# A gated convolution block on eight cores: four of five engine lists laid out anew, GpSimd with 8 and 10 adds in the middle batches, 89 clock-keeping matmuls instead of 151

## The chip, the cores and the metric

The kernel runs on the 8 cores of one Trainium2 chip. Each core takes 8 of the 64 images, with no exchange between cores. The time is that of the device in microseconds (us), for the slowest core.

## What is computed

Cut to what matters (x is 64 x 256 x 56 x 56, float32):

```python
HIDDEN, PIXELS, CUT = 196, 3136, 1568
v = group_norm(x, groups=32)                 # no affine part
y = mean(v, axis=channels)                   # 64 x 3136
y = relu(y @ W1.T)                           # 64 x 196
y = sigmoid(y @ W2.T)                        # 64 x 3136, the gates
idx = argsort(abs(y), axis=1)[:, :CUT]       # the smaller half of an image's gates
y[rows, idx] = 0
out = x + y.reshape(64, 1, 56, 56)           # the same gate for all 256 channels
```

The smaller half is to be zeroed exactly, ties by position. The kernel finds the median gate of an image by a search in ten steps.

## The kernel before

**Tiling.** The 8 images of a core are handled in 4 batches of 2: (0, 1), (2, 3), (4, 5), (6, 7). An image is 256 channels by 3136 pixels, on 128 partitions with two channels each, 3.2 MB; six fit into SBUF (`xs`). Images 6 and 7 are loaded into the places of images 0 and 1, when these have been stored. An image is loaded in halves of the pixels and by channel, so in four pieces of 784 KB. It is stored in parts of one to four eighths (`STORE_ENDS`).

**One image.** TensorE sums the channels of a group (`sums`, S), ScalarE adds along the rows (R), TensorE makes the means (`pilot`, M0, and `means`, M) and the variance (V), between which ScalarE squares the image (Q) and keeps the results (U0, U, V); GpSimd makes the coefficients (B); TensorE then makes the normalised mean of each pixel (`to_pixels`, X), ScalarE keeps it (K). For images 0 and 1 VectorE does the squares' part (BN, DV).

**One batch.** TensorE multiplies by W1 (`first_layer`, L1), ScalarE copies (A), TensorE adds the parts (`hidden_units`, H), ScalarE applies the relu (E), TensorE multiplies by W2 (`second_layer`, L2, in four groups), ScalarE applies the sigmoid (Z). Then two things run side by side. VectorE searches: ten steps of a count over the gates (C), whose sums TensorE spreads over the partitions (`totals`, T), and a narrowing of the candidate (ND). And the gates are split into three bfloat16 terms, with ScalarE (D) and GpSimd (D, two additions, the second behind ScalarE's second term). At the end VectorE counts the ties, forms the masked gates out of the sum of the split (CT, which waits for the second addition) and applies the tie mask (MK).

**The adds.** A batch has 16 pieces (i = 0 to 15, eight of each image). For each TensorE spreads the masked gates over the partitions (`spread`, SP) into one of three banks of PSUM, and either VectorE adds them to the image (A), or ScalarE copies them to SBUF (G) into one of four buffers and GpSimd adds them (A). `ON_POOL` lists the pieces of each batch that GpSimd takes. A bank comes free when VectorE's add or ScalarE's copy of the piece three before is done, and TensorE waits for that in order:

```python
if former in on_pool[former_pair]:
    pe.wait_ge(copied, pooled + 1)
else:
    pe.wait_ge(added, by_vector + 1)
```

**Clock-keeping.** `keep_clock` (W, n) issues n matmuls of 128 x 512 whose result nobody reads.

```python
for _ in range(times):
    t.matmul(bank[:, :], before, before.unsqueeze(1).to_broadcast([P, 4, P]), start=True, stop=True)
```

**Order.** Each engine works off its own list of tasks, written out by hand, in order: an instruction that waits holds up all behind it on its engine. SyncE issues all loads and stores from one list and waits in that list for the adds of a part before it stores it. The engines' lists name tasks as (task, batch or image, first, end).

## Time and profile before

| | us |
|---|---|
| median of 3 runs (lowest, highest) | 191.98 (191.04, 192.24) |
| the profiled execution, its own time | 191.6 |
| its span on the slowest core (core 4) | 189.8 |
| spans of the eight cores | 182.0 to 189.8 |
| TensorE busy (matmuls) | 140.7, 74% |
| VectorE / ScalarE / GpSimd busy | 108.1 / 74.1 / 59.4 |
| bytes moved by a core's DMA | 56.8 MB, mean 299 GB/s |

A busy share of an engine is a mean over the whole span and says little here, where stages have different limits. The profile's slices cut the span into 40 parts of 4.745 us. In the rows PE is TensorE, DVE VectorE, ACT ScalarE, POOL GpSimd, SPq SyncE's queue of DMA issues; L488 is line 488 of the kernel.

### The profile page before, as it was taken

The page shows a single profiled execution, that of the slowest core. Times are in us where ns is not written, and L with a number is a line of the kernel's source. Part 1 is how long each engine was busy: PE and PEld are TensorE (multiplying, and loading weights), DVE is VectorE, ACT ScalarE, POOL GpSimd, SP SyncE. Part 2 cuts the span into 40 slices and gives each one's busy share as a digit, 9 for nine tenths or more (in the row PEclk, how much of TensorE's full clock was granted, in tenths as well). Part 3 has the DMA queues.
Part 4 walks back from the last instruction along what each step waited for, and adds up shares of the span by engine and source line. Part 5 has one row for each costly group of instructions (what it writes and reads, how often), then busy time and mean ns, then how long its engine had stood idle before and what let it go on. Part 6 is the DMA issues. An engine that isn't in the chain of part 4 may idle for free.

```text
span 189.8 us, 3333 instructions; the slowest of 8 cores (182.0 to 189.8 us)
## 1 busy us (share of the span) xinstructions
PE 140.7 (74%) x1271; PEld 61.7 (33%) x1271; DVE 108.1 (57%) x280; ACT 74.1 (39%) x173; POOL 59.4 (31%) x60
## 2 busy tenths in 40 slices
PE   0069999997997999999979995979999731147200
PEld 0023455742332526436335521353464110011000
DVE  0069494004668589406456687844686877889400
ACT  2001212014869478569637554747002540013200
POOL 6000011003003262005001068640203889729910
PEclk9999999999999889798797899985978965555555
DMA  6999999999999999995999999999941688089996
GB/s 187 252 296 334 353 339 305 355 311 334 329 338 324 336 328 324 387 367 130 247 301 400 220 267 309 325 390 355 342 173 64 273 342 339 1 348 370 349 384 241
DMA packets 13432, 56.80 MB, mean 299 GB/s; under 512 B 1108, under 2 KB 2644, under 8 KB 13284
## 3 DMA queue, kind: packets, MB, share of 16 engines
q1 hardware_dynamic: 13128, 56.30, 88.7%
q10 hardware_dynamic: 288, 0.29, 0.5%
q8 instruction: 10, 0.16, 0.3%
q14 instruction: 6, 0.05, 0.1%
HBM read 30.90 MB, written 25.69 MB: 298 GB/s over the span
## 4 chain that ended last, share of the span: by engine, by line
DMA 40%; PE 18%; SPq 15%; DVE 11%; POOL 5%; issue 3%; ACT 2%; POOLq 1%; ACTq 0%
DMA out<-xs 20%; DMA xs<-x 20%; SPq L249 11%; PE net_bank L488 4%; POOL xs L700 4%; DVE marks L774 4%; DVE xs L737 3%; PE stat_bank L381 3%; PE spread_ps L474 3%; PE net_bank L408 2%; PE sums_ps L332 2%; SPq L279 2%; PE net_bank L440 2%; PE count_bank L448 1%; SPq L259 1%
## 5 line engine op out<-in xcount | busy, mean ns | idle before, releaser
L488 PE MATMUL net_bank<-count_consts 128*128 128x512 f16 x145 | 42.6, 421 | 11.7 <-DMA count_consts<-count_table 11.1
L700 POOL TENSOR_TENSOR xs<-xs,gate_copy 128x784 f32<-128x784 f32 x22 | 40.4, 1853 | 31.4 <-ACT gate_copy L635 31.4
L737 DVE TENSOR_TENSOR xs<-xs,spread_ps 128x784 f32<-128x784 f32 x42 | 38.4, 967 | 8.0 <-PE spread_ps L474 7.7
L574 ACT ACTIVATE marks<-xs,small 128x1568 uint8<-128x1568 f32 x24 | 38.4, 1602 | 0.5
L774 DVE TENSOR_SCALAR_CACHE_REDUCE marks<-gates,count_consts 128x392 uint8<-128x392 f32 x40 | 24.8, 621 | 20.9 <-ACT gates L616 19.6
L332 PE MATMUL sums_ps<-xs,consts 128*32 128x392 f32 x256 | 28.9, 539 | 5.2 <-DMA xs<-x 4.9
L474 PE MATMUL spread_ps<-masks,count_consts 128*128 128x392 bf16 x64 | 20.7, 395 | 6.0 <-DVE xs L737 3.1
L488 PEld LDWEIGHTS net_bank<-count_consts 128*128 128x128 f16 x145 | 13.5, 109 | 28.6 <-DMA count_consts<-count_table 11.1
L748 DVE BATCH_NORM_STATS2 masks<-xs 128x6 f32<-128x392 f32 x32 | 15.2, 552 | 11.0 <-DMA count_consts<-count_table 11.0
L635 ACT COPY gate_copy<-spread_ps 128x392 f32<-128x392 f32 x22 | 10.4, 485 | 26.7 <-PE spread_ps L474 24.5
L779 DVE SCALAR_TENSOR_TENSOR count_consts<-count_bank,count_consts 128x16 int32<-128x16 f32 x40 | 7.0, 175 | 23.4 <-PE count_bank L448 23.4
L543 ACT ACTIVATE group_sums<-sums_ps 128x392 f32<-128x392 f32 x16 | 7.9, 493 | 26.7 <-PE sums_ps L332 26.7
L673 POOL TENSOR_SCALAR small<-small 128x1 f32<-128x1 f32 x6 | 1.8, 298 | 45.6 <-ACT small L585 45.6
L448 PE MATMUL count_bank<-count_consts,small 128*128 128x16 f16 x40 | 7.4, 186 | 10.6 <-DVE marks L774 10.5
L408 PE MATMUL net_bank<-w_sb,pixels 128*32 128x196 f32 (+1 forms) x224 | 14.2, 406 | 0.0
L676 POOL TENSOR_TENSOR small<-small,consts 128x1 f32<-128x1 f32 x8 | 5.2, 645 | 28.4 <-ACT small L582 27.9
L381 PE MATMUL stat_bank<-small,group_sums 128*128 128x4 f32 (+1 forms) x112 | 13.8, 248 | 0.0
L474 PEld LDWEIGHTS spread_ps<-masks,count_consts 128*128 128x128 bf16 x64 | 5.4, 104 | 24.7 <-DVE xs L737 17.3
L381 PEld LDWEIGHTS stat_bank<-small,group_sums 128*128 128x128 f32 (+1 forms) x112 | 13.0, 185 | 0.5
L440 PE MATMUL net_bank<-w_sb,hidden 128*32 128x392 f32 x128 | 12.6, 500 | 0.0
L448 PEld LDWEIGHTS count_bank<-count_consts,small 128*128 128x128 f16 x40 | 4.3, 106 | 19.7 <-DVE marks L774 18.0
L332 PEld LDWEIGHTS sums_ps<-xs,consts 128*32 128x32 f32 x256 | 5.8, 113 | 14.0 <-DMA xs<-x 8.6
(61 smaller groups left out, 109.9 us busy)
## 6 DMA issues: line engine op xcount, KB each, us to landing
xs<-x SPq DMA_DIRECT2D x32, 784.0 KB, 23.9
out<-xs SPq DMA_DIRECT2D x18, 784.0 KB, 14.2
out<-xs SPq DMA_DIRECT2D x5, 1568.0 KB, 6.3
w_sb<-w SPq DMA_DIRECT2D x1, 2352.0 KB, 27.7
out<-xs SPq DMA_DIRECT2D x5, 392.0 KB, 3.5
w_sb<-w SPq DMA_DIRECT2D x2, 784.0 KB, 29.5
out<-xs SPq DMA_DIRECT2D x1, 1176.0 KB, 6.1
w_sb<-w_rest SPq DMA_DIRECT2D x2, 392.0 KB, 29.8
```

The costliest lines, as they stand in the source:

```text
L249: sp.dma_start(xs[:, n % SLOTS, t2, cols], x_v[n, :, t2, cols]).then_inc(loaded[n % SLOTS][h][t2], 16)
L332: last = t.matmul(sums_ps[32 * q:32 * q + 32, b, 0:PIECE], channel_to_rows, xs[:, n % SLOTS, t2, lo:lo + PIECE], start=t2 == 0, stop=t2 == 1)
L381: last = t.matmul(pixel_ps[0:m, k * QUARTERS:(k + 1) * QUARTERS], group_sums[:, n % 2, lo:lo + m], coef, start=False, stop=k == CHUNKS - 1)
L408: last = t.matmul(parts_ps[32 * q:32 * q + 32, :], pixels[0:m, 2 * c:2 * c + 32], w1_sb[0:m, c, :], start=k == 0, stop=k == CHUNKS - 1)
L440: last = t.matmul(net_ps[32 * q:32 * q + 32, :], hidden[:, u, window:window + 2 * ROWS], w2_sb[:, u, half, q, :], start=c == 0, stop=c == 3)
L474: t.matmul(spread_ps[j % SPREADS][:, 0:PIECE], wide(terms[:, 2 * c + a:2 * c + a + 1], P), upper(masks[:, pair % 2, :]), start=True, stop= ...
L488: t.matmul(bank[:, :], before, before.unsqueeze(1).to_broadcast([P, 4, P]), start=True, stop=True)
L574: sc.activation(unread, xs[:, n % SLOTS, t2, h * CUT:(h + 1) * CUT], ACT.Square, bias=minus_shift[n % 2], accum_out=squares[n % 2][:, j:j ...
L700: nc.gpsimd.tensor_tensor(values, values, gate, ALU.add).then_inc(pool_added, 1)
L737: v.tensor_tensor(values, values, gate, ALU.add).then_inc(added, 1)
L748: return v.bn_stats(stats[:, j * 6:j * 6 + 6], xs[:, n % SLOTS, t2, lo:lo + PIECE])
L774: v.tensor_scalar(ties, gates[:], value[k], None, ALU.is_lt, ALU.add, accum_out=below).then_inc(counted, 1)
```

## The change

The lists of TensorE, ScalarE, GpSimd and VectorE are laid out anew; SyncE's list has the same tasks in the same order. GpSimd takes 8 adds of batch 1 instead of 5 and 10 of batch 2 instead of 9 (batches 0 and 3 as before), and the clock-keeping matmuls fall from 151 to 89. Of these, 123 before and 71 now stand ahead of the sums of the last piece of image 7; 28 and 9 between these and the first layer of batch 3; none and 9 (W 3 and W 6) behind that. No function is changed.

```diff
-ON_POOL = ((2, 4), (2, 6, 7, 10, 15), (2, 5, 7, 10, 11, 12, 13, 14, 15), (2, 5, 7, 10, 13, 15))
+ON_POOL = ((2, 4), (1, 3, 5, 7, 9, 11, 13, 15), (1, 3, 5, 7, 9, 10, 11, 13, 14, 15), (2, 5, 7, 10, 13, 15))
...
-                 (T, 2, 4), (W, 4), (M, 7), (W, 3), (T, 2, 5), (W, 6), (T, 2, 6), (W, 6), (T, 2, 7), (V, 7),
-                 (W, 3), (T, 2, 8), (W, 3), (X, 7, 0, 3), (T, 2, 9), (X, 7, 3, 7), (W, 2), (T, 2, 10),
+                 (X, 6, 0, 4), (T, 2, 4), (X, 6, 4, 7), (W, 2), (T, 2, 5), (W, 1), (M, 7),
+                 (W, 1), (T, 2, 6), (SP, 1, 9, 12), (T, 2, 7), (V, 7), (W, 3), (T, 2, 8),
+                 (SP, 1, 12, 13), (W, 1), (SP, 1, 13, 15), (W, 1), (T, 2, 9), (X, 7, 0, 7),
+                 (SP, 1, 15, 16), (T, 2, 10), (L1, 3, 0, 7), (SP, 2, 0, 1), (H, 3),
...
-                               (A, 2, 7), (A, 2, 10), (D, 3, 0), (A, 2, 11), (D, 3, 1), (A, 2, 12), (A, 2, 13),
+                               (A, 2, 10), (A, 2, 11), (A, 2, 13), (A, 2, 14),
+                               (A, 2, 15), (D, 3, 0), (D, 3, 1), (A, 3, 2),
```

TensorE between total 4 and total 8 of batch 2, that is behind the landing of image 7. L448 is a total, L488 clock-keeping, L359 the means, L315 the variance of image 7. Before:

```order
L448 MATMUL count_bank<-count_consts,small 128x16
L488 MATMUL net_bank<-count_consts 128x512 x4
L359 MATMUL stat_bank<-small,consts 32x1 x8
L488 MATMUL net_bank<-count_consts 128x512 x3
L448 MATMUL count_bank<-count_consts,small 128x16
L488 MATMUL net_bank<-count_consts 128x512 x6
L448 MATMUL count_bank<-count_consts,small 128x16
L488 MATMUL net_bank<-count_consts 128x512 x6
L448 MATMUL count_bank<-count_consts,small 128x16
L315 MATMUL stat_bank<-small,consts 32x4 x4
L488 MATMUL net_bank<-count_consts 128x512 x3
L448 MATMUL count_bank<-count_consts,small 128x16
```

The same place now, from the rest of the pixels of image 6 (L387) on. L454 is a total, L494 clock-keeping, L365 the means, L321 the variance, L480 a spread:

```order
L387 MATMUL stat_bank<-small,group_sums 128x4 x3
L494 MATMUL net_bank<-count_consts 128x512 x2
L454 MATMUL count_bank<-count_consts,small 128x16
L494 MATMUL net_bank<-count_consts 128x512
L365 MATMUL stat_bank<-small,consts 32x1 x8
L494 MATMUL net_bank<-count_consts 128x512
L454 MATMUL count_bank<-count_consts,small 128x16
L480 MATMUL spread_ps<-masks,count_consts 128x392 x3
L454 MATMUL count_bank<-count_consts,small 128x16
L321 MATMUL stat_bank<-small,consts 32x4 x4
L494 MATMUL net_bank<-count_consts 128x512 x3
L454 MATMUL count_bank<-count_consts,small 128x16
```

Between totals 4 and 8 there were 22 clock-keeping matmuls and are now 7, with three spreads of batch 1 (pieces 9 to 11) among them; four more spreads follow up to total 10.

GpSimd from its last add of batch 1 to the end. L700 is an add, L690 an addition of the split, L673 to L681 the coefficients of image 7. Before:

```order
L700 TENSOR_TENSOR xs<-xs,gate_copy 128x2x392
L673 TENSOR_SCALAR small<-small 128x1
L676 TENSOR_TENSOR small<-small,consts 128x1
L681 TENSOR_TENSOR small<-consts,small 128x4
L700 TENSOR_TENSOR xs<-xs,gate_copy 128x2x392 x4
L690 TENSOR_TENSOR masks<-gates,narrow 128x392
L700 TENSOR_TENSOR xs<-xs,gate_copy 128x2x392
L690 TENSOR_TENSOR masks<-masks,narrow 128x392
L700 TENSOR_TENSOR xs<-xs,gate_copy 128x2x392 x10
```

And now, with L715 an add and L705 an addition of the split, from the coefficients of image 7 on:

```order
L688 TENSOR_SCALAR small<-small 128x1
L691 TENSOR_TENSOR small<-small,consts 128x1
L696 TENSOR_TENSOR small<-consts,small 128x4
L715 TENSOR_TENSOR xs<-xs,gate_copy 128x2x392 x14
L705 TENSOR_TENSOR masks<-gates,narrow 128x392
L705 TENSOR_TENSOR masks<-masks,narrow 128x392
L715 TENSOR_TENSOR xs<-xs,gate_copy 128x2x392 x6
```

Of the 14 adds ahead of the two additions of batch 3's split, four are the last of batch 1 and ten are all of batch 2; before, four adds of batch 2 stood ahead of the first addition and five ahead of the second.

## Rows read from the trace of the kernel before

**Rows 1.** The cores: us from first to last instruction, mean granted TensorE clock

```profile
core 4: 189.8 us, clock 0.842
core 5: 182.8 us, clock 0.874
```

**Rows 2.** The page's 40 slices: TensorE clock in tenths, GB/s moved

```profile
PEclk9999999999999889798797899985978965555555
...
GB/s 187 252 296 334 353 339 305 355 311 334 329 338 324 336 328 324 387 367 130 247 301 400 220 267 309 325 390 355 342 173 64 273 342 339 1 348 370 349 384 241
```

**Rows 3.** The chain that ended last: start us, us, what

```profile
71.08 19.20 DMA out<-xs
...
93.91 19.40 DMA out<-xs
...
113.70 10.64 DMA xs<-x
```

**Rows 4.** TensorE's timeline: start us, us, what, count [idle before]

```profile
35.76 2.66 PE L408 MATMUL net_bank<-w_sb,pixels 16*32 16x196 f32 x56
...
96.45 0.87 PE L332 MATMUL sums_ps<-xs,consts 128*32 128x392 f32 x8 [1.38 <-DMA xs<-x]
...
124.38 0.87 PE L332 MATMUL sums_ps<-xs,consts 128*32 128x392 f32 x8 [1.47 <-DMA xs<-x]
...
131.60 2.22 PE L488 MATMUL net_bank<-count_consts 128*128 128x512 f16 x6
...
139.41 4.34 PE L408 MATMUL net_bank<-w_sb,pixels 16*32 16x196 f32 x56
...
145.10 0.35 PE L474 MATMUL spread_ps<-masks,count_consts 128*128 128x392 bf16 x1 [0.29 <-DVE xs L737]
...
169.50 0.51 PE L474 MATMUL spread_ps<-masks,count_consts 128*128 128x392 bf16 x1 [0.41 <-DVE xs L737]
```

**Rows 5.** VectorE's timeline: masks of batches 1 and 3, first count

```profile
107.20 0.57 DVE L808 TENSOR_TENSOR masks<-masks,marks 128x392 f32<-128x392 f32 x1
...
150.42 0.62 DVE L774 TENSOR_SCALAR_CACHE_REDUCE marks<-gates,count_consts 128x392 uint8<-128x392 f32 x1 [0.39 <-ACT gates L616]
...
164.92 0.62 DVE L797 SCALAR_TENSOR_TENSOR masks<-gates,count_consts,masks 128x392 f32<-128x392 f32 x1
...
167.31 0.57 DVE L808 TENSOR_TENSOR masks<-masks,marks 128x392 f32<-128x392 f32 x1
```

**Rows 6.** A stretch of core 4: busy us by engine, clock, DMA, GB/s

```profile
127.00:133.80 6.80, 6.80 (x38) 2.97 (x39) 2.29 (x9) 3.67 (x7) 0.00 (x0) 0.55 1.04 354
```

**Rows 7.** Two stretches of core 5, the same columns

```profile
121.50:134.06 12.56, 12.04 (x105) 6.76 (x102) 9.57 (x37) 6.66 (x16) 4.22 (x8) 1.00 1.03 375
134.06:136.80 2.74, 2.66 (x58) 1.61 (x56) 2.63 (x5) 0.01 (x1) 0.00 (x0) 1.00 1.01 351
```

**Rows 8.** GpSimd's timeline: a split of batch 0, then batches 2 and 3

```profile
45.91 0.94 POOL L690 TENSOR_TENSOR masks<-masks,narrow 128x392 f32<-128x392 f32 x1 [0.73 <-ACT narrow L624]
...
145.03 1.88 POOL L700 TENSOR_TENSOR xs<-xs,gate_copy 128x784 f32<-128x784 f32 x1 [8.06 <-ACT gate_copy L635]
...
156.97 0.93 POOL L690 TENSOR_TENSOR masks<-masks,narrow 128x392 f32<-128x392 f32 x1 [1.12 <-ACT narrow L624]
157.86 7.21 POOL L700 TENSOR_TENSOR xs<-xs,gate_copy 128x784 f32<-128x784 f32 x4
...
171.88 9.04 POOL L700 TENSOR_TENSOR xs<-xs,gate_copy 128x784 f32<-128x784 f32 x5 [0.29 <-ACT gate_copy L635]
```

**Rows 9.** SyncE's issues of stores: start us, us, count

```profile
91.43 3.29 SPq L259 DMA_DIRECT2D out<-xs  x4
...
165.19 17.43 SPq L259 DMA_DIRECT2D out<-xs  x11
```

**Rows 10.** DMA issued from 169.3 to 170.2: KB, us to landing

```profile
out<-xs SPq DMA_DIRECT2D x1, 392.0 KB, 3.2
```

**Rows 11.** Groups from 125 to 142: busy us, mean ns of one

```profile
L488 PE MATMUL net_bank<-count_consts 128*128 128x512 f16 x28 | 9.4, 479 | 0.0
```

159 lines of the change are left out of this document (94 added, 65 removed).

## The prediction

> **What bounds the kernel now.** Begin with the cores [rows 1]: core 4 is the slowest (189.8 us), core 5 is 7 us shorter and was granted a higher clock. The sum below is made on core 4.
>
> The slices [rows 2] show mostly 300 to 390 GB/s up to about 137 us, with two shallow dips where the stores of images 0 and 1 end (130 and 220), and then two holes (173 and 64, later 1). Up to there the kernel moves bytes: the input of images 0 to 5, the stores of images 0 and 1, the input of images 6 and 7. The chain of waits [rows 3] agrees: a store of image 0 is in flight from 71.08 for 19.20 us, one of image 1 from 93.91 for 19.40 us, and the last of image 7 is there at 113.70 + 10.64 = 124.34. From that moment no transfer is awaited on which the end depends. What counts is the path from "image 7 is here" to "the last gates are masked", and then the stores of images 6 and 7.
>
> That path on core 4, by timelines:
> - from the landing at 124.34 to the end of the first layer of batch 3 at 139.41 + 4.34 = 143.75 [rows 4]: 19.4 us. I call this end E.
> - from E to the first count of batch 3 on VectorE at 150.42 [rows 5]: 6.7 us.
> - from the first count to the finished mask at 167.31 + 0.57 = 167.88 [rows 5]: 17.5 us. So the mask is ready at E + 24.1.
> - from the mask to the end of the span: 21.9 us. Sixteen adds and 6.4 MB of stores, at 340 to 380 GB/s, so the stores set the pace [rows 2].
>
> Two more facts. First, the clock. The stretch 127.00 to 133.80 was granted 0.55 of full speed [rows 6], and the first layer of batch 3 took 4.34 us where that of batch 0, in the part of the slices where the clock is full, took 2.66 [rows 2, 4]. Core 5 was at 1.00 from 121.5, when its image 7 was in, to the end of its first layer at 136.8: 15.3 us instead of 19.4 [rows 7]. The clock is worth up to 4 us here. Second, GpSimd. The mask needs two splits of the gates done there; the second ends at 156.97 + 0.93 = 157.90, and VectorE takes it with its masked product at 164.92 [rows 5, 8]. 7.0 us to spare.
>
> **The change up to the landing of image 7: nothing.** 52 fewer clock-keeping matmuls (W in the lists), all adds of batch 0 and the new places of the counts of batches 0 to 2 lie in a part where transfers anchor the work anew. Image 0's stores need 19 us to land, since the queue is full of loads when they go out [rows 3]; going out 1 or 2 us earlier or later changes no landing. In the middle the change sets the sums of image 6 ahead of totals 4, 5 and 8 of batch 1. TensorE waits for the second piece of that input until 96.45 [rows 4], so total 4 comes at 97.3 and total 5 at 100 to 102, the counts end later, and the mask of batch 1 with them: from 107.8 [rows 5] to about 113 to 116. What covers that: its stores are queued behind image 7 anyway and are early enough if they go out by 122. But one thing has no other cover. The last adds of batch 0 (pieces 11 to 15) now stand between the counts of batch 1, piece 15 behind count 8, 6.5 us behind total 5 by my walk (row sums, a pilot, two counts, an add). The last quarter of image 1 thus goes out at 107 to 109 instead of 94 [rows 9]. It landed at 93.91 + 19.40 = 113.31 and image 7 waits for that. Even a half quarter took 3.2 us on an idle queue [rows 10], so it must be out by about 109. I take 0 us and keep this as a rival.
>
> **From the landing to E.** Behind the landing TensorE had 28 W with 9.4 us busy, 0.336 each [rows 11]. Now there are 9, which frees 19 x 0.336 = 6.4 us. Added in the same stretch are seven spreads (pieces 9 to 15 of batch 1) at 0.35 us at full and 0.51 at half clock [rows 4]: 2.5 to 3.6 us. The rest is no difference of sums, because a step of the count on VectorE takes some 1.33 us (ten in 14.5, less an add and the count of ties) and two adds of 0.97 now stand between steps. Walking it: sums to 125.25; first part of the pixels of image 6 to 126.5, total 4; their rest and two W to 128.6, total 5; W, means, W to 130.0, total 6; three spreads to 131.5, total 7; variance and three W to 133.3, total 8; spreads 12 to 14, two W and count 9 to 135.2, total 9; pixels of image 7 (2.0 us at full, 2.3 at half; their coefficients are there at about 133.8, as the variance of image 7 now follows total 7) to 137.3; spread 15 to 137.6, total 10. Then the first layer: 2.66 or 4.34 us. E lies between 139.3 (full clock all the way, 15.0 us, beside core 5's 15.3 with the order of before) and 143.0 (half clock all the way). I take dips like those of before, one right behind the landing and one over part of the layer, so that it takes 3.8 from 137.6 on: E = 141.4 against 143.75. **Gain 2.3 us.**
>
> **From E to the mask: a new bound.** VectorE's own path keeps its length, E + 24.1: ten counts with one add among them, piece 9 before and piece 12 now. GpSimd's path does not. Before, it did four adds, split 0, one add, split 1, then four more. Now it does ten adds and then both splits. Its first add of batch 2 began at 145.03, 1.3 us behind E [rows 8]; now it is piece 1, spread behind the hidden units, and I put it 0.6 later, at E + 1.9. Ten adds at 1.81 (7.21 / 4 and 9.04 / 5) make 18.1, and two splits with ScalarE between them 0.93 + 0.73 + 0.94 = 2.6 [rows 8]: the second split is done at E + 22.6. VectorE then needs 3.0 us, from the masked product at 164.92 to 167.88. Mask at E + 25.6. **So 1.5 us of the gain are lost in GpSimd's queue**, and nothing is to spare. Mask at 141.4 + 25.6 = 167.0, 0.9 us earlier.
>
> The second half of image 5's stores goes out earlier too: before at 165.19, when GpSimd's last add of batch 2 was done [rows 8, 9], now at E + 20.0 = 161.4. That fills the second hole of the slices, but the first store of the last batch landed 3.2 us behind its issue already [rows 10], so I count 0 for it, at most 1 us. Nine W between totals 0, 1 and 2 of batch 3 are hidden in the waits of that chain at full clock, and cost up to 2 us on VectorE's path at half clock, of which GpSimd's longer path covers 1.5.
>
> **The sum.** Profiled run: 191.6 us, with a span of 189.8. Minus 2.3, plus 1.5, 0 elsewhere: 190.8. The median of the runs is 0.4 above the profiled run, so 191.2 against 191.98.
>
> **A rule on the clock.** The rows show a grant of 0.55 in the stretch behind the wait for image 7 (1.47 us in one piece on core 4) [rows 4, 6]. The Trainium skill (TensorE: Matmul & The Clock Gate, section "HAM oscillation — how this bites in real kernels") says that matmul bursts with waits for DMA between them start at the half clock each time; by that rule thinning out W hurts, and core 5's unbroken 1.00 is not had again. What that would cost is rival 3, priced from rows.
>
> **The rivals.**
> 1. *Forecast*: dips as before, E near 141.4, GpSimd sets the mask. 191.2. Chance 0.42.
> 2. *Full clock up to E*, as on core 5. E = 139.3, mask 164.9, 3.0 earlier: 189.0. For it: that core did it, and TensorE has fewer waits behind totals. Against: the time is that of the slowest core, and core 4 shows dips with three times the W. Chance 0.25.
> 3. *Half clock until the second layer is done*, the side that is slower. E = 143.0. The second layer has four groups of four matmuls as wide as those of the sums, 0.87 us a group at full clock [rows 4] and, by 4.34 / 2.66, 1.4 at half: 2.1 us more, so the first count comes at E + 8.8. Ten counts and mask, 17.5, and 0.7 for the W between totals: 170.0, 2.1 later, 194.1. It decides from the point where the second layer is slow as well; with only the first slow, the next case holds. Chance 0.13.
> 4. *Half clock up to E, full afterwards.* E = 143.0, mask 168.6, 0.7 later: 192.7. The cut in W then does no more than pay for GpSimd's longer queue. This is also where a change that moves nothing would end. Chance 0.12.
> 5. *Image 7 comes late*, because the last quarter of image 1 goes out behind 109. Each us behind that point is a us at the end; 3 us late with the forecast's other terms gives 194. Chance 0.08.
>
> **From the cases to the numbers.** A measurement of this kernel tells about 1% (1.9 us) from no change. Faster by more: rival 2 and the forecast's lower edge, 0.28. Slower by more: rivals 3 and 5, 0.21. Within: 0.51. The range reaches to rival 2 and to rivals 3 and 5: 188.7 to 194.1.
>
> **What would show it.** On the slowest core of the changed profile: image 7 there at 124, give or take 1 (if later, with the store of image 1's last quarter out behind 109, rival 5); the 56 matmuls of the last first layer in 2.7 or 4.3 us, and the granted clock from 127 to 147; GpSimd without a gap from E + 2 through ten adds and two splits, and VectorE's masked product waiting for the second. The forecast is wrong if VectorE does not wait for that split, if E is outside 139.3 to 143.0, or if mask to end is not 21.9, give or take 1.

## The result, and the profile after

The changed kernel takes **196.2 us** (median of 4 runs, 195.62 to 197.22); the kernel before took 191.58 beside it (4 runs, 191.04 to 192.24). The ratio is **1.029, interval 1.024 to 1.034**: 4.6 us slower. I had forecast 191.2 with a range to 194.1. In some executions the four cores of one half of the chip are granted a lower clock and take longer; the ratios leave these out, and experiments 2 and 7 have no ratio because most of their runs, and the profiled one of 7, were of that kind.

The profiled execution took 197.22 us. Its cores, first column the span (compare [rows 1]):

```profile
core 0: 192.7 us, clock 0.789
core 1: 195.4 us, clock 0.791
core 3: 189.6 us, clock 0.814
```

Core 1 is the slowest and is read below. Clock and bytes in its 40 slices of 4.9 us, against [rows 2]: the half-clock digits (5) now also fill the stretch from about 93 to 121 us. GB/s has a hole at 132 to 142 us (223 and 2), where before has one at 138 to 147 (173 and 64), and a new dip at 122 (156); the empty slice of before at 161 (1) is gone.

```profile
PEclk9999999999999759999555556997558995555555
...
GB/s 131 270 303 324 343 330 304 360 309 334 329 323 339 328 306 331 412 268 182 266 376 359 144 223 401 156 355 223 2 327 206 347 358 285 286 167 347 370 354 243
```

The end of the chain of work that ended last (start us, us, what) is what the forecast said of the tail. GpSimd stands in it with ten adds and both splits:

```profile
142.99 4.93 PE net_bank L414 x56
149.77 15.01 POOL xs L715 x9
164.78 1.26 issue
166.04 1.85 POOL xs L715
167.88 0.90 POOL masks L705
169.50 0.93 POOL masks L705
```

GpSimd's and VectorE's timelines of core 1 (start us, us, what, count, [idle before, released by]), which answer to [rows 8] and [rows 5]:

```profile
149.77 18.11 POOL L715 TENSOR_TENSOR xs<-xs,gate_copy 128x784 f32<-128x784 f32 x10 [3.77 <-ACT gate_copy L647]
167.83 0.94 POOL L705 TENSOR_TENSOR masks<-gates,narrow 128x392 f32<-128x392 f32 x1
169.50 0.92 POOL L705 TENSOR_TENSOR masks<-masks,narrow 128x392 f32<-128x392 f32 x1 [0.73 <-ACT narrow L636]
```

```profile
120.79 0.57 DVE L827 TENSOR_TENSOR masks<-masks,marks 128x392 f32<-128x392 f32 x1
...
123.01 0.61 DVE L793 TENSOR_SCALAR_CACHE_REDUCE marks<-gates,count_consts 128x392 uint8<-128x392 f32 x1
...
154.43 0.62 DVE L793 TENSOR_SCALAR_CACHE_REDUCE marks<-gates,count_consts 128x392 uint8<-128x392 f32 x1 [0.39 <-ACT gates L628]
...
170.46 0.63 DVE L816 SCALAR_TENSOR_TENSOR masks<-gates,count_consts,masks 128x392 f32<-128x392 f32 x1 [1.48 <-POOL masks L705]
...
172.86 0.57 DVE L827 TENSOR_TENSOR masks<-masks,marks 128x392 f32<-128x392 f32 x1
```

The mask of batch 3 is finished at 173.43, and the span ends 22.0 later, as before (21.9). What misses is E, the end of the first layer of batch 3. TensorE's timeline, against [rows 4]:

```profile
127.48 0.87 PE L338 MATMUL sums_ps<-xs,consts 128*32 128x392 f32 x8
...
128.81 0.87 PE L338 MATMUL sums_ps<-xs,consts 128*32 128x392 f32 x8
...
130.54 0.41 PE L383 MATMUL stat_bank<-small 128*128 128x28 f32 x2 [0.86 <-POOL small L696]
...
131.70 0.17 PE L454 MATMUL count_bank<-count_consts,small 128*128 128x16 f16 x1
...
142.92 4.95 PE L414 MATMUL net_bank<-w_sb,pixels 16*32 16x196 f32 x56
```

E = 147.87, where I had 141.4 and at worst 143.0. The last two pieces of image 7 are summed from 127.48 and 128.81 on, with no idle time before them, and the last had landed at 125.1. TensorE doesn't wait for it; it comes late to it. So it is on all cores of the change: the last sums start 0.6 to 6.0 us behind the landing, where on seven of the eight cores of before they start within 0.3 us of it. Then it waits at 130.54 for GpSimd, for the coefficients of image 6, and total 4 of batch 2 follows at 131.70 where my walk had 126.5.

Two cores of this one run show that the landing is no longer the anchor, that is the event from which the rest of the path is counted. The windows run from the first count of batch 2 (I call its start C2) to E: us, PE busy, PEld, DVE, ACT, POOL, granted clock, DMA share, GB/s. First core 0, then core 3:

```profile
119.35:144.94 25.59, 23.59 (x194) 12.43 (x190) 21.38 (x58) 12.76 (x31) 19.13 (x16) 0.68 0.48 190
```

```profile
117.88:140.30 22.42, 20.06 (x193) 9.91 (x189) 20.07 (x56) 12.75 (x31) 18.74 (x16) 0.85 0.63 236
```

By the landings in the trace core 0 had image 7 at 119.2, core 3 at 123.1. Yet core 0 was done 4.6 us *later*, having started the count 1.5 later and had the lower clock.

**Where the time went, in the mean of the eight cores** of the two profiled executions. Image 7 lands at 122.5 before and 122.9 after: no change. C2 goes from 115.8 to 119.8, E from 140.3 to 143.9, the mask of batch 3 from 164.5 to 170.5. So 3.6 us stand ahead of E and 2.4 between E and the mask (24.2 before, 26.6 after). How much of this is the list and how much the execution? Experiments 12 and 13 below run before's list up to E, on other chips: their C2 is 118.1 and 118.6, their E 141.2 both. The change's list up to C2 also ran in experiments 3, 14 and 15 (the last two with some adds thinned behind C2): C2 119.7 to 120.7, E 143.7 to 145.0. Over all of them C2 comes 2.6 us later (120.1 against 117.5) and E 3.2 (144.1 against 140.9). So E moves by 3.2 to 3.6 us, and C2 by 2.6 to 4.0.

### The profile page after: what moved, and what is told of

It reads as the page before. It is cut to its first block, busy times and chain, and to the rows that moved or that the text cites. A ratio compares the mean times of both kernels' runs of the same rounds, so it can differ in the third digit from the quotient of the medians.

```text
span 195.4 us, 3217 instructions; the slowest of 8 cores (189.6 to 195.4 us)
## 1 busy us (share of the span) xinstructions
PE 137.9 (71%) x1209; PEld 60.1 (31%) x1209; DVE 106.7 (55%) x276; ACT 75.4 (39%) x177; POOL 67.0 (34%) x64
## 4 chain that ended last, share of the span: by engine, by line
DMA 26%; PE 23%; SPq 19%; POOL 16%; DVE 4%; issue 3%; ACT 3%; POOLq 1%; ACTq 0%
DMA xs<-x 20%; SPq L249 17%; POOL xs L715 14%; DMA out<-xs 6%; PE net_bank L414 5%; PE stat_bank L387 4%; PE sums_ps L338 3%; PE net_bank L494 3%; PE net_bank L446 2%; PE spread_ps L480 2%; DVE xs L756 2%; POOL masks L705 1%; SPq L279 1%; ACT gate_copy L647 1%; PE stat_bank L383 1%
## 5 line engine op out<-in xcount | busy, mean ns | idle before, releaser
L715 POOL TENSOR_TENSOR xs<-xs,gate_copy 128x784 f32<-128x784 f32 x26 | 48.2, 1885 | 23.3 <-ACT gate_copy L647 23.3
L756 DVE TENSOR_TENSOR xs<-xs,spread_ps 128x784 f32<-128x784 f32 x38 | 35.9, 968 | 16.8 <-PE spread_ps L480 16.8
L494 PE MATMUL net_bank<-count_consts 128*128 128x512 f16 x88 | 28.2, 438 | 12.6 <-DMA count_consts<-count_table 11.9
L338 PE MATMUL sums_ps<-xs,consts 128*32 128x392 f32 x256 | 31.1, 569 | 6.5 <-DMA xs<-x 6.5
L793 DVE TENSOR_SCALAR_CACHE_REDUCE marks<-gates,count_consts 128x392 uint8<-128x392 f32 x40 | 24.8, 621 | 14.0 <-ACT gates L628 12.8
L480 PE MATMUL spread_ps<-masks,count_consts 128*128 128x392 bf16 x64 | 22.3, 413 | 6.9 <-DVE masks L827 4.3
L647 ACT COPY gate_copy<-spread_ps 128x392 f32<-128x392 f32 x26 | 12.3, 486 | 26.3 <-PE spread_ps L480 25.1
L387 PE MATMUL stat_bank<-small,group_sums 128*128 128x4 f32 (+1 forms) x112 | 15.9, 265 | 0.0
L494 PEld LDWEIGHTS net_bank<-count_consts 128*128 128x128 f16 x88 | 8.1, 109 | 23.9 <-DMA count_consts<-count_table 11.9
L387 PEld LDWEIGHTS stat_bank<-small,group_sums 128*128 128x128 f32 (+1 forms) x112 | 14.9, 207 | 1.2 <-issue 0.6
L454 PE MATMUL count_bank<-count_consts,small 128*128 128x16 f16 x40 | 7.5, 188 | 10.8 <-DVE marks L793 10.6
L446 PE MATMUL net_bank<-w_sb,hidden 128*32 128x392 f32 x128 | 14.0, 552 | 0.4 <-ACT hidden L620 0.3
L480 PEld LDWEIGHTS spread_ps<-masks,count_consts 128*128 128x128 bf16 x64 | 6.1, 113 | 23.5 <-DVE xs L756 11.5
L454 PEld LDWEIGHTS count_bank<-count_consts,small 128*128 128x128 f16 x40 | 4.2, 106 | 26.5 <-DVE marks L793 21.8
L338 PEld LDWEIGHTS sums_ps<-xs,consts 128*32 128x32 f32 x256 | 5.9, 114 | 15.1 <-DMA xs<-x 10.5
## 6 DMA issues: line engine op xcount, KB each, us to landing
w_sb<-w SPq DMA_DIRECT2D x1, 2352.0 KB, 26.6
```

The source lines that it names most:

```text
L338: last = t.matmul(sums_ps[32 * q:32 * q + 32, b, 0:PIECE], channel_to_rows, xs[:, n % SLOTS, t2, lo:lo + PIECE], start=t2 == 0, stop=t2 == 1)
L387: last = t.matmul(pixel_ps[0:m, k * QUARTERS:(k + 1) * QUARTERS], group_sums[:, n % 2, lo:lo + m], coef, start=False, stop=k == CHUNKS - 1)
L446: last = t.matmul(net_ps[32 * q:32 * q + 32, :], hidden[:, u, window:window + 2 * ROWS], w2_sb[:, u, half, q, :], start=c == 0, stop=c == 3)
L480: t.matmul(spread_ps[j % SPREADS][:, 0:PIECE], wide(terms[:, 2 * c + a:2 * c + a + 1], P), upper(masks[:, pair % 2, :]), start=True, stop= ...
L715: nc.gpsimd.tensor_tensor(values, values, gate, ALU.add).then_inc(pool_added, 1)
L756: v.tensor_tensor(values, values, gate, ALU.add).then_inc(added, 1)
```

## The experiments

All changes are in the lists of tasks of the engines. "Front" is what stands in them up to the mask of batch 1, "tail" what follows the first layer of batch 3. I read the same times on all eight cores of each profiled run; the means are in a table behind the last experiment. Each is one execution on one chip, and before's median on these chips went from 190.18 to 193.07 us, so a difference of 1 to 2 us between two rows of the table is not safe; the ratios are each taken against before on the same chip.

**1. More W in the middle.** My first reading was the clock: core 1 was at half of it from 93 to 121. 30 W stand around totals 3 to 6 of batch 1 in place of 5, so 25 more (the expectation says 30).

```
- (M,5),(W,1),(T,1,3),(S,6,0,2),(T,1,4),(W,4),(S,6,2,3),(T,1,5),(V,5)...
+ (W,3),(M,5),(W,5),(T,1,3),(W,3),(S,6,0,1),(W,5),(S,6,1,2),(T,1,4),(W,6),(S,6,2,3),(T,1,5),(W,3),(V,5)...
```

> The changed kernel (196.2 us) with 30 clock-keeping matmuls more, 25 to 35 us ahead of the first layer of batch 2's neighbourhood: 3 to 6 at a time around the sums of image 6 and totals 3 to 6 of batch 1, where the changed kernel's TensorE waits for image 6. Theory A (the clock fell to half from about 93 to 120 us, which put the mask of batch 1 and so the whole of batch 2's count behind image 7's landing): the clock is at full for most of 93 to 120, the mask of batch 1 is ready by 113 to 116 on the slowest core instead of 121.4, E (end of the last first layer) moves from 147.9 to about 144, and the time falls by 3 to 4 us to 192 to 193. Rival B (the loss is GpSimd's queue behind E and the order of the sums, not the clock): the clock may come back, E stays within 1 us, and the time is 195 to 197.

Measured: 197.67 us (197.37 to 199.96), ratio 1.037 (1.026 to 1.048). The half-clock time between 60 us and C2 fell from 27.3 to 14.9 us, but C2 didn't move (119.6). Image 7 landed at 126.8 in the mean, 3.9 later, as the last store of image 1 went out later. That is rival 5's mechanism, but not its price. On core 1 TensorE does wait for image 7 here:

```profile
129.36 0.87 PE L338 MATMUL sums_ps<-xs,consts 128*32 128x392 f32 x8 [1.18 <-DMA xs<-x]
...
142.54 4.75 PE L414 MATMUL net_bank<-w_sb,pixels 16*32 16x196 f32 x56
```

E is 147.29, *earlier* than the change's 147.87 on its core 1, though the last sums start 0.5 us later (128.81 there). In the mean of the cores E is 0.9 later. So buying the clock back in the middle with W doesn't bring C2 forward, and a late landing moves E by less than a quarter of its delay. What full clock would be worth there without the time that the 25 W take is not shown.

**2. The same with early splits.** The edit of 1 and of 3 together.

> Both edits in one kernel: the 30 clock-keeping matmuls in the middle and the early splits. If both causes are real and independent, the gains add: 4 to 5.5 us less than the changed kernel, 190.7 to 192, level with the kernel before. If only the split matters, 194.8. If neither, 196.

Measured: 197.95 us (196.22 to 199.84). It says no more than 1 does.

**3. Early splits.** The first split of batch 3 behind four of the ten adds on GpSimd, the second behind five; ScalarE's part of the second moves along.

```
- (A,2,7),(A,2,9),(A,2,10),(A,2,11),(A,2,13),(A,2,14),(A,2,15),(D,3,0),(D,3,1)
+ (A,2,7),(D,3,0),(A,2,9),(D,3,1),(A,2,10),(A,2,11),(A,2,13),(A,2,14),(A,2,15)
```

> The changed kernel with the two splits of batch 3 back among GpSimd's adds of batch 2 (behind the fourth and the fifth of ten, ScalarE's second term behind its copy of piece 11), all else as in the changed kernel. Theory (GpSimd's queue makes the mask E + 25.6 where VectorE's path needs E + 24.1): the masked product no longer waits for the split, the mask comes at E + 24.1 to 24.3, and the time falls by 1.3 to 1.5 us to about 194.8. Rival (the late stores of image 5, now issued 1.9 us later, take the gain back): within 0.5 us of 196.2.

Measured: 195.34 us (194.19 to 195.9), ratio 1.019 (1.009 to 1.028). The mask comes 25.6 behind E in place of 26.6, E stays (143.7). So 1.0 us of the mask is this queue; in the medians it is 0.9, which the intervals of the two ratios don't tell from nothing.

**4. Few W in the old order.** Before's lists with 91 W in place of 151, thinned evenly.

> The kernel before in its own order with its own adds, but the clock-keeping matmuls cut from 151 to 91, each group to about half. Theory A (the clock-keeping matmuls hold the clock, and cutting them is the loss): longer stretches at half clock, and 2 to 5 us slower than before, 194 to 197. Rival C (the new order is the loss: with the old order the clock does not depend on them, and they only delay the totals of batch 2): 1 to 2 us faster than before, 189.5 to 191.

Measured: 192.62 us (191.71 to 193.05, 10 runs), ratio 1.005 (1.001 to 1.008). Behind C2 the half-clock time rises from 5.9 to 13.4 us, and E comes 1.4 later. So this cut in W (123 to 77 ahead of the last sums of image 7, 28 to 14 behind them) costs 0.5% in the old order, not 3%.

**5. Totals first.** In the change's list, the sums of image 6 and the first layer of batch 2 go back behind the totals of batch 1.

```
- (T,1,3),(S,6,0,2),(T,1,4),(W,4),(S,6,2,3),(T,1,5)...(T,1,8),(L1,2,0,7),(T,1,9)
+ (T,1,3),(T,1,4),(W,4),(S,6,0,1),(T,1,5),(V,5),(SP,0,14,16),(S,6,1,2)...(T,1,9),(S,6,2,4),(T,1,10),(L1,2,0,7)
```

> The changed kernel with TensorE's list put back in one place only: the totals of batch 1 ahead of the sums of image 6 (total 4 no longer behind its first two pieces, total 5 behind one, total 8 no longer behind the last two), and totals 9 and 10 ahead of the first and second layer of batch 2. Theory (TensorE's order: the totals of batch 1 are held up by transfers of image 6 and by the layers of batch 2, so the mask of batch 1, at 116 to 121 us, comes 9 to 13 us later than before, the second batch's count starts later and ends behind image 7's statistics): the mask of batch 1 falls to 108 to 111, E behind image 7's landing shrinks from 21 us (mean of the cores) to about 18, and the time falls by 2 to 3.5 us to 193 to 194. Rival (the late mask is covered by the waits for image 7, E is set behind the landing): the mask moves, E does not, 195.5 to 196.5.

Measured: 195.18 us (195.09 to 197.11), ratio 1.021 (1.015 to 1.027). Total 10 of batch 1 comes 5.4 us earlier (109.7 from 115.1), but C2 only 0.9, and the half-clock time behind it grows to 15.5 us. E is no earlier (144.5).

**6. Totals first and early splits.**

> As the one with the totals first, and the two splits of batch 3 back among GpSimd's adds of batch 2. If both causes are real: another 1 us less (the early splits alone gave 0.9 us), 192 to 193. What then remains above the kernel before lies in the adds of batches 0 and 1 and in the clock.

Measured: 194.27 us (192.76 to 195.24), ratio 1.013 (1.006 to 1.020). Of the lists that keep the change's eight and ten adds and its cut in W it is the best, and it is still behind before.

**7. Also the adds of batch 0 out of the count of batch 1.**

```
- (A,0,10),(C,1,0),(A,0,11),(ND,1,0)...
+ (A,0,10),(A,0,11),(A,0,12),(A,0,13),(A,0,14),(A,0,15),(C,1,0),(ND,1,0)...
```

> As the last one, and VectorE's adds of pieces 11 to 15 of batch 0 back ahead of the first count of batch 1, with their spreads ahead of it on TensorE. Theory (the five adds between the counts lengthen them, 0.97 us each less what the waits cover): the mask of batch 1 comes 1 to 3 us earlier still, the last store of image 1 goes out before 95, and the time is 191 to 192. If this beats the kernel before (191.6), GpSimd's 8 and 10 adds are worth something and the order was the whole loss; if it ends level with the last one, the adds between the counts were free.

Measured: 201.42 us (200.2 to 202.35, 6 runs). The first count of batch 1 starts at 92.9, in the change at 88.6: the five adds now stand ahead of it in one piece of 4.5 us. And from total 0 to total 10 it takes 19.6 us, in experiment 5 with the adds between the counts 19.0. If this one execution can be compared, the adds had been filling waits; the time itself is no measure of the edit.

**8. Few W behind the landing, in the old order.** 28 W between totals 3 and 10 of batch 2 become 9.

> The kernel before with the clock-keeping matmuls behind image 7's landing cut from 28 to 9 and all else, the 123 ahead of it included, as it was. It prices the term of the sum that stood alone there: if the 6.4 us of TensorE that they free come off the path, the totals of batch 2 run at VectorE's 1.33 us a step and the time falls by 2 to 3 us, 188.6 to 189.6. If the clock falls in their place (the cut of all groups together left the time within 0.5%), 191 to 193.

Measured: 191.5 us (189.54 to 192.97, 10 runs), ratio 0.999 (0.995 to 1.003). This is the term on which my forecast of a gain stood. It frees 6.4 us of W, but the half-clock time rises from 5.9 to 13.4 us and E comes no earlier (140.9, before 140.3). What core 4 was granted from the landing to E:

```profile
122.90:142.40 19.50, 17.79 (x150) 9.44 (x149) 13.57 (x45) 7.92 (x17) 5.49 (x8) 0.66 0.85 300
```

**9. Grafts.** Now the lists of the two kernels are cut on all four engines and joined the other way round, so that one half of the change acts alone. First the new front with the old rest:

> The lists of the change up to the mask of batch 1, the lists of before (with its 5 and 9 adds on GpSimd) behind it; the kernel computes the same. Theory A: the end of the first layer of batch 3 (E) hangs on the first count of batch 2 (C2), 24 to 25 us behind it, and the front of the change sets C2 late (119.8 in the mean of the cores against 115.8). Then C2 119 to 120, E 143 to 144.5, and the kernel is about as slow as the change less GpSimd's longer queue: 194 to 195.5. Theory B: the stretch behind the landing of image 7 (spreads and adds put between totals, few W) makes E late. Then E is back at 140 to 141 whatever C2 does, and the kernel takes 191 to 192.5.

Measured: 199.91 us (198.85 to 200.56), ratio 1.035 (1.029 to 1.041). C2 is 126.1: the mask of batch 1 comes late as in the change, and before's list has six adds of VectorE between that mask and the count. So its 1.035 holds a wait that neither kernel has, and is no price of the front. The end also comes 23.5 us behind the mask in place of 22.1, for which I have no cause. Both theories had C2 wrong, but E still follows it (149.0, 22.8 behind C2, 23.9 behind the landing), and theory B, which had E back at 140 to 141, is out.

**10. The old front with the change's rest.**

> The lists of before up to the mask of batch 1, those of the change behind it (8 and 10 adds on GpSimd, both splits of batch 3 behind ten adds); the kernel computes the same. Theory A: C2 is back at 115.5 to 117, E at 140 to 141.5, only GpSimd's queue is left of the loss: mask at E + 25.6 on the slowest cores, 192.5 to 193.5. Theory B: E stays at 143 to 144.5, time 195 to 196.5.

Measured: 197.7 us (195.73 to 203.57), ratio 1.024 (1.016 to 1.033). C2 is back (116.3) and, in this execution, E with it (141.4), as theory A said; experiment 11 has the same list up to there and E at 144.3. The time is not: the mask of batch 3 comes 28.0 behind E. Here is a cause that neither theory had. On the slowest core E is 139.52 + 3.77 = 143.29. GpSimd, and VectorE finishing the mask of batch 2:

```profile
135.58 8.26 POOL L696 TENSOR_TENSOR xs<-xs,gate_copy 128x784 f32<-128x784 f32 x4
...
147.08 1.85 POOL L696 TENSOR_TENSOR xs<-xs,gate_copy 128x784 f32<-128x784 f32 x1 [3.23 <-ACT gate_copy L631]
149.31 14.50 POOL L696 TENSOR_TENSOR xs<-xs,gate_copy 128x784 f32<-128x784 f32 x8 [0.38 <-ACT gate_copy L631]
```

```profile
138.34 1.31 DVE L792 SCALAR_TENSOR_TENSOR masks<-gates,count_consts,masks 128x392 f32<-128x392 f32 x1
...
139.77 2.43 DVE L800 TENSOR_TENSOR_SCAN ranks<-marks,small 128x392 int16<-128x392 uint8 x1
142.23 2.03 DVE L802 SCALAR_TENSOR_TENSOR marks<-ranks,marks 128x392 uint8<-128x392 int16 x1
144.30 0.57 DVE L803 TENSOR_TENSOR masks<-masks,marks 128x392 f32<-128x392 f32 x1
```

The ten adds can't start before the mask of batch 2 is there (144.87) and spread. Three operations of that mask are also slow while GpSimd adds beside them: 1.31, 2.43 and 2.03 us.

**11. The same with early splits.**

> As old_front, with the first split of batch 3 behind four and the second behind five of GpSimd's ten adds. Theory A: E 140 to 141.5, mask at E + 24.1 to 24.6, so 191 to 192, the time of before. Theory B: 194.5 to 195.5.

Measured: 197.01 us (195.28 to 197.91), ratio 1.020 (1.012 to 1.027). The mask is 24.7 behind E, as theory A had it, but E itself is 144.3 in this run: 17.7 of the 27.0 us from C2 to E are at half clock, against 13.3 in experiment 10 with the same list up to there. Both theories missed.

This run has a partner on the same chip: experiment 13 has the same early splits, the same ten adds and before's list up to E, and takes 193.76 us. The two masks come 24.7 and 24.5 behind E, so the tail is the same, and C2 is even 1.3 earlier here. Yet E is 3.1 later (144.3 against 141.2), and the time 3.2 us longer. What differs is the list from the mask of batch 1 to E: 9 W in place of 28, seven spreads more, eight adds on GpSimd. It costs 3 us with the front of before, and the intervals of the two ratios (1.012 to 1.027 and 0.998 to 1.009) don't touch.

**12. The new tail alone,** and **13. the new tail with early splits.** Before's lists up to the first layer of batch 3.

```
 12: (A,2,1),(A,2,3)...(A,2,15),(D,3,0),(D,3,1)     13: as in experiment 3
```

> The lists of before up to the first layer of batch 3, those of the change behind it, with both splits behind ten adds: the late split alone. It computes the same. Theory: the mask of batch 3 comes at E + 25.6, or 26.5 behind the mask of batch 2 where that is the later one, against E + 24.4 with early splits (new_tail_split). So 1 to 1.5 us over new_tail_split, 1.5 to 2.5 us over before. Rival: the adds of GpSimd only wait for the hidden units, and the mask of batch 2 plays no part; E + 25.6 on all cores.

> The lists of before up to the first layer of batch 3; behind it those of the change, ten adds on GpSimd in batch 2 and its splits of batch 3 behind four and five of them. By my reading of the tail this moves nothing that counts: E 140 to 141, mask at E + 24.1 to 24.6, 191 to 192. If ten adds or the earlier store of image 5's second half do anything, the distance from the mask to the end (21.9) shows it. A rival: adds on GpSimd beside VectorE's counts slow both down, and the mask comes at E + 25.5 or later even with the early splits, 193.

Measured: 194.59 us (192.52 to 195.76, 10 runs), ratio 1.008 (1.004 to 1.012), and 193.76 us (191.31 to 194.95, 11 runs), ratio 1.003 (0.998 to 1.009). The mask comes 25.5 and 24.5 behind E; in before 24.2. GpSimd's timelines, core 0 of each:

```profile
144.81 18.09 POOL L697 TENSOR_TENSOR xs<-xs,gate_copy 128x784 f32<-128x784 f32 x10 [8.58 <-ACT gate_copy L633]
162.86 0.93 POOL L687 TENSOR_TENSOR masks<-gates,narrow 128x392 f32<-128x392 f32 x1
164.52 0.92 POOL L687 TENSOR_TENSOR masks<-masks,narrow 128x392 f32<-128x392 f32 x1 [0.73 <-ACT narrow L622]
```

```profile
145.05 7.33 POOL L697 TENSOR_TENSOR xs<-xs,gate_copy 128x784 f32<-128x784 f32 x4 [6.99 <-ACT gate_copy L633]
152.35 0.92 POOL L687 TENSOR_TENSOR masks<-gates,narrow 128x392 f32<-128x392 f32 x1
153.24 1.83 POOL L697 TENSOR_TENSOR xs<-xs,gate_copy 128x784 f32<-128x784 f32 x1
155.04 0.92 POOL L687 TENSOR_TENSOR masks<-masks,narrow 128x392 f32<-128x392 f32 x1
```

This isolates the step of my forecast that held: ten adds ahead of the splits cost 1.3 us of mask, and the same ten adds with the splits among them cost nothing that the time can tell (mask 24.5 against 24.2). The distance from mask to end is 22.3 us in both, before 22.1, in the mean of the cores, so the earlier store of image 5 brings nothing.

**14. Two thin adds on VectorE.** The change, with two adds of batch 1 on 4 of 392 columns; the other columns get no gate.

```
+ if pair == 1 and i in (10, 12):
+     values, gate = values[:, :, 0:4], gate[:, :, 0:4]
```

> The change, but VectorE's adds of pieces 10 and 12 of batch 1 (between the last steps of the count of batch 2) work on 4 of the 392 columns; the other columns of these pieces don't get their gate. Theory: behind the first count of batch 2 VectorE's queue is full (ten steps of 1.33 and six adds), so the two adds cost 1.7 us of the way to total 10; E comes 1.5 to 1.9 us earlier and the kernel takes 194.3 to 195. Rival: the way is set by TensorE and the coefficients of image 7; E moves by less than 0.5.

Measured: 197.79 us (197.31 to 198.72), ratio 1.027 (1.024 to 1.031). From C2 to total 10 of batch 2 it takes 19.3 us, in the change 19.4. The theory falls: these adds of VectorE aren't what paces the count. That they lie in waits for TensorE is my reading.

**15. Three thin adds on GpSimd.** The same two lines in GpSimd's add, for pieces 11, 13 and 15.

> The change, but GpSimd's adds of pieces 11, 13 and 15 of batch 1 (which run beside the last steps of the count and the mask of batch 2) work on 4 of the 392 columns; the others don't get their gate. Theory: these adds slow VectorE's operations of the mask (1.14 and 2.04 us in place of 0.62 and 0.57) when both engines work in SBUF. Then these are back at 0.62 and 0.57, the mask of batch 2 comes 2 us earlier, and GpSimd's adds of batch 2 start earlier where they waited for it: 0 to 1.5 us off the time. Rival: the durations stay, as they come from something else (a wait on the bank, the clock).

Measured: 196.36 us (195.69 to 196.82), ratio 1.019 (1.015 to 1.022). The mask of batch 2, first two lines of it from the change, core 1, then this run, core 3:

```profile
140.63 1.14 DVE L816 SCALAR_TENSOR_TENSOR masks<-gates,count_consts,masks 128x392 f32<-128x392 f32 x1
144.39 2.04 DVE L826 SCALAR_TENSOR_TENSOR marks<-ranks,marks 128x392 uint8<-128x392 int16 x1
...
140.22 0.62 DVE L818 SCALAR_TENSOR_TENSOR masks<-gates,count_consts,masks 128x392 f32<-128x392 f32 x1
142.72 0.15 DVE L824 TENSOR_TENSOR small<-small,count_bank 128x1 f32<-128x1 f32 x1 [1.88 <-PE count_bank L457]
142.91 1.03 DVE L826 TENSOR_TENSOR_SCAN ranks<-marks,small 128x392 int16<-128x392 uint8 x1
143.98 0.57 DVE L828 SCALAR_TENSOR_TENSOR marks<-ranks,marks 128x392 uint8<-128x392 int16 x1
```

The masked product, the scan and the comparison of ranks are at their short times. From total 10 to the finished mask of batch 2 it takes 2.8 us, in the change 5.0, and the mask of batch 3 is 25.7 behind E, in the change 26.6. The theory holds.

**16. The old start.** Before's lists up to total 0 of batch 1, the change's behind it.

> The lists of before up to total 0 of batch 1, with all adds of batch 0 in front of its count; those of the change behind it. It computes the same. Theory: the place of the sums of image 6 and of the first layer of batch 2 between the totals of batch 1 costs most: total 10 of batch 1 at 111 to 113 and C2 at 118 to 119, E 142.5 to 143.5, 194.5 to 195.5. Rival: the adds between counts and the later start are the cost; C2 at 116.5, E at 141, 193 to 194.

Measured: 202.41 us (201.73 to 203.5), ratio 1.051 (1.047 to 1.056). It tells nothing of the question, since the graft made a wait of its own. GpSimd on the slowest core:

```profile
107.61 0.92 POOL L686 TENSOR_TENSOR masks<-masks,narrow 128x392 f32<-128x392 f32 x1 [18.57 <-ACT narrow L620]
108.52 0.30 POOL L669 TENSOR_SCALAR small<-small 128x1 f32<-128x1 f32 x1
```

The second split of batch 1 waits 18.6 us for ScalarE, and the coefficients of image 5 are queued behind it. One task in the wrong place of one queue makes this list slower than the whole change.

**17. The old start, mended,** and **18. the same with totals first.** 17 has `(B,5)` ahead of `(D,1,0),(D,1,1)` on GpSimd; 18 adds the edit of experiment 5.

> As old_start, with the coefficients of image 5 ahead of both splits of batch 1 on GpSimd, as the change has them; in old_start they waited 18.6 us behind the second split. What this leaves is the late start and the adds of batch 0 taken out of the count of batch 1. Theory: these are about half of what the front costs. C2 at 118 (the change 119.8 to 120.7, the lists of before 116 to 118.5), E at 142 to 143, 194 to 195.5. Rival: the sums of image 6 and the first layer of batch 2 between the totals are all of it; C2 119.5 or later, 195.5 to 197.

> As old_start_b, and the sums of image 6 and the first layer of batch 2 stand behind the totals of batch 1 again, as in totals_first. Theory: total 10 of batch 1 at 105 to 107, C2 at 116.5 to 117.5, E at 141 to 142.5: what is left over before is the late split and the mask of batch 2 (1.3 to 2.2 us), 193 to 195. Rival: C2 doesn't follow total 10 of batch 1 (it moved by 0.9 where total 10 moved by 5.4 in totals_first), stays at 118.5 or later, 195 to 196.

Measured: 195.58 us (195.18 to 195.95), ratio 1.029 (1.025 to 1.033), and 195.62 us (193.69 to 196.14, 5 runs), ratio 1.029 (1.025 to 1.033). C2 is 118.6 and 116.5, as the theory said. But the second no longer helps E (141.9 and 141.7): 9.9 us at half clock became 13.9. And neither helps the ratio, which is the change's own. The chip was faster, before took 190.18 on it, so the early C2 and E are in part the chip's.

**The table.** Means over eight cores of each profiled run, us. C2 and E as above; "half" is the time at half clock between C2 and E, which is twice the part of the window that the granted clock lacks of 1 (core 0 above: 25.59 x 0.32 x 2 = 16.4); "mask" is the distance from E to the finished mask of batch 3.

| kernel | C2 | half | E | E - C2 | mask | ratio |
|---|---|---|---|---|---|---|
| before | 115.8 | 5.9 | 140.3 | 24.5 | 24.2 | 1 |
| change | 119.8 | 11.3 | 143.9 | 24.1 | 26.6 | 1.029 |
| 1 W in the middle | 119.6 | 13.1 | 144.8 | 25.3 | 27.5 | 1.037 |
| 2 W and early splits | 119.2 | 11.6 | 143.8 | 24.6 | 25.8 | none |
| 3 early splits | 119.7 | 11.4 | 143.7 | 24.1 | 25.6 | 1.019 |
| 4 before, few W | 117.0 | 13.4 | 141.7 | 24.7 | 24.2 | 1.005 |
| 5 totals first | 118.9 | 15.5 | 144.5 | 25.6 | 25.6 | 1.021 |
| 6 and early splits | 118.6 | 15.1 | 144.1 | 25.5 | 24.6 | 1.013 |
| 8 before, 9 late W | 116.7 | 13.4 | 140.9 | 24.2 | 24.2 | 0.999 |
| 9 new front | 126.1 | 5.6 | 149.0 | 22.8 | 24.2 | 1.035 |
| 10 old front | 116.3 | 13.3 | 141.4 | 25.2 | 28.0 | 1.024 |
| 11 with early splits | 117.3 | 17.7 | 144.3 | 27.0 | 24.7 | 1.020 |
| 12 new tail | 118.1 | 3.4 | 141.2 | 23.1 | 25.5 | 1.008 |
| 13 with early splits | 118.6 | 3.7 | 141.2 | 22.6 | 24.5 | 1.003 |
| 14 thin VectorE adds | 120.7 | 12.3 | 145.0 | 24.3 | 26.1 | 1.027 |
| 15 thin GpSimd adds | 120.3 | 9.9 | 143.8 | 23.5 | 25.7 | 1.019 |
| 16 old start | 125.4 | 14.1 | 150.2 | 24.8 | 25.6 | 1.051 |
| 17 old start, mended | 118.6 | 9.9 | 141.9 | 23.3 | 27.3 | 1.029 |
| 18 and totals first | 116.5 | 13.9 | 141.7 | 25.2 | 26.0 | 1.029 |

The column "half" falls into two groups. The four kernels with 28 W between the last sums of image 7 and the first layer of batch 3 (before, 9, 12, 13) have 3.4 to 5.9 us; all others, with 14 or 9, have 9.9 to 17.7. Experiment 8 is the single edit of this. So the cut in W is what lengthened the half-clock time behind C2.

Of the kernels with the change's list between C2 and E I take eleven (the change and 3, 5, 6, 10, 11 and 14 to 18). A straight line fitted through E - C2 and the half-clock time of their 88 cores gives **E = C2 + 19.6 + 0.39 x half**, with 0.6 us of scatter. With the landing of image 7 as a further term, its weight comes out between 0.01 and 0.13, by the form of the fit and with or without experiments 1, 2 and 7: a landing 1 us later goes with an E at most 0.13 later. In the three kernels with before's list up to E (before, 12, 13; 24 cores) a fit with C2, the landing and the half-clock time gives the landing 0.5 and C2 0.4, so there the landing did count. A fit of this kind shows what goes together; it doesn't show what causes what.

## Why the prediction was wrong

The mechanism of the tail was right, the path up to E was wrong, and E was the larger part. Two steps of that path failed, and the experiments don't give each its share.

- **"The change up to the landing of image 7: nothing"** is the first step that failed. What I expected there did happen: the mask of batch 1 moved from 107.9 to 117.8 in the mean (I had 113 to 116), and its stores were covered. But not only stores hang on that mask. The first count of batch 2 stands behind it in VectorE's list: 7.3 to 9.9 us behind on the cores of before, so that it had room, and 1.3 to 2.9 in the change, where the room is used up. And the coefficients of image 6 stand behind the gates' split and the adds of batch 1 in the queues of ScalarE and GpSimd. I anchored the walk at "image 7 is here", since in before's slowest core TensorE waits 1.47 us for it [rows 4]. In the change nothing waits for its last piece, and E hangs on C2, 4.0 us later in this pair of profiles. Experiment 9 (C2 late, E late), 1 (landing late, E hardly) and cores 0 and 3 of the change show it. Experiments 10 and 18 (C2 early, E early) fit it, 5, 6 and 11 (C2 earlier, E not) don't: there the second step takes over.
- **"Gain 2.3 us" behind the landing** is the second step that failed. Experiments 11 and 13, one chip and one tail, put the list from the mask of batch 1 to E at a loss of 3.2 us, with C2 no later. The term of that step, 6.4 us freed by 19 W, was taken with the clock left as it was. The fewer W may well shorten the list: by the fitted line the change needs 19.6 + 0.39 x 5.9 = 21.9 us from C2 with before's share of half clock, where before takes 24.5, so 2.6 less, as an estimate from that fit. But half clock went from 5.9 to 11.3 us, which takes back 0.39 x 5.4 = 2.1; in experiment 11, with 17.7, it takes back 4.6. Experiment 8 shows the same in the old order: 19 W fewer and no gain. This is the mechanism of rivals 3 and 4. I had seen the dips [rows 6] and taken dips like those of before as given, though the W that I removed stood exactly there. The Trainium skill (TensorE: Matmul & The Clock Gate, section "HAM oscillation — how this bites in real kernels") says that bursts of matmuls with waits for DMA between them start at half clock again. By that rule the cut hurts, and the traces agree in the outcome: half clock nearly doubled, and while two cores of before had none between C2 and E, every core of the change had at least 6.8 us. But in that stretch TensorE's waits in the change are not for a DMA, except one of 1.31 us for an earlier piece of image 7 on core 7; the others are for GpSimd (0.84 to 0.86 us) and for VectorE and ScalarE (0.13 to 0.61).
- **"1.5 us lost in GpSimd's queue"** was right: 1.3 in experiment 12 against before, and on core 1 the ten adds begin 1.9 behind E, the second split is done at E + 22.55 and the mask at E + 25.6, each within 0.1 of the forecast. What I left out is that these adds also wait for the mask of batch 2. It comes 5.0 us behind total 10 in place of 2.8, since GpSimd's own adds of batch 1 slow it (experiment 15), and on four cores of the change it is later than E and sets the start: mask at E + 26.6 in the mean.
- **"Mask to end 21.9"** was right (22.0), and so was 0 for the earlier store of image 5 (experiments 12 and 13).
- **Rival 5** (image 7 late) didn't happen; the last store of image 1 went out at 106.7 in the mean (forecast 107 to 109), and image 7 came at 122.9, before 122.5. When experiment 1 made it happen, a landing 3.9 later moved E by 0.9, not by as much: its price rested on the same wrong anchor.

The sum in the mean of the cores: C2 +4.0, shorter list -2.6, half clock +2.1, together +3.5 (measured 3.6); late splits +1.3 and, as what is left of 2.4, the late mask of batch 2 +1.1 (experiment 15 takes back 0.9 of it); 6.0 at the mask. The first three close almost by construction, as the line was fitted to E - C2, so they divide the loss and don't prove it. The slowest core's span went from 189.8 to 195.4, 5.6; the medians differ by 4.6.

What stays open: why lists that bring C2 forward (5, 6, 10, 11, 18) run longer at half clock behind it, 13 to 18 us, and lose there what they won. I can only say that they do. By the time, undoing the front gives nothing back: with early splits the change is at 1.019 (1.009 to 1.028) and with early splits and the old front at 1.020 (1.012 to 1.027). Also open is how much of the 4.0 us of C2 belongs to which edit: the old front as a whole gives back 3, the start 1.2 and the order of the totals 0.9 to 2.1, on chips on which before's median differs by up to 2.9 us, so these are no more than rough. No version tried is faster than before.

## What to carry to other kernels

An anchor of the path is read for the changed list, not taken over: if an edit delays something else on the path by more than the wait that a transfer causes (here C2 by 2.6 to 4.0 us against a wait of 1.47), the transfer stops being the anchor, and every term counted from it has to be counted anew. When "covered" is said of a late result, list all that waits for it: here the stores were covered and the next batch's gates were not. The time of clock-keeping matmuls that stand where the clock dips can't be booked as a gain when they go; and work moved to GpSimd is priced twice, once in its queue and once in what it does to VectorE's operations beside it.

## What the runs showed of the hardware

**GpSimd's adds hold up some VectorE operations.** With GpSimd adding from 135.58 to 143.84 (experiment 10), the masked product takes 1.31 us (0.62 alone), the scan 2.43 (1.03), the comparison of ranks 2.03 (0.57). With thin adds they take 0.62, 1.03 and 0.57. VectorE's counts beside the same adds stay at 0.62 us, and so do its own adds from the spread's bank at 0.97. The Trainium skill (SBUF — State Buffer, section "SBUF: two separate sides") says that a VectorE operation with two SBUF inputs and a GpSimd operation that reads SBUF exclude each other, and that the second one blocks until the first is through. The trace agrees: the slow ones have two inputs in SBUF, and none is longer by more than one add (1.84 us): 0.69, 1.40 and 1.46.

All 104 comparisons of ranks that ran beside one of GpSimd's adds in the profiles of this case took 2.02 to 2.05 us, all 536 others 0.57; of VectorE's counts 2424 ran beside such an add, and all stayed at 0.61 to 0.63. Of 104 scans beside an add 71 stayed at 1.03 and 33 took 2.15 to 2.46.

**Fewer clock-keeping matmuls, more half clock, and no time won.** With 28 W between the last sums of image 7 and the first layer, TensorE was at half clock for 3.4 to 5.9 us between C2 and E, with 14 or 9 for 9.9 to 17.7. In experiment 8 the 6.4 us that 19 W had taken were freed and the time stayed (ratio 0.999, 0.995 to 1.003).

**A long stretch at half clock with little idle time in it.** Core 0 of the change was granted half clock for the last 16.4 of the 25.59 us from C2 to E, and was busy for 23.59 of the 25.59. In the 9 us at full clock before it, its waits were of 0.26 to 0.85 us.

**A us at half clock goes with 0.39 us in the fit**, less than the 0.5 that a path made of TensorE's work alone would lose. That the rest falls into waits in which TensorE's speed doesn't matter is my reading.
